# A two-layer model on eight cores: the own stages in the last block of preceding tokens, and parts of the set-up, in another order

## The chip, the cores and the metric

One Trainium2 chip; the program runs on all 8 of its cores, each with its own tokens and without any exchange. The metric is the device time of one launch, in microseconds of the slowest core. Of the kernel before, three runs took 896.88, 890.77 and 939.96 us: median 896.88.

## The reference

The input `x` is 2 sequences of 2048 tokens by 256 features. Everything is float32.

```python
xn = _layernorm(x)
s = _L0_attn_ref(xn, ...)      # x + mamba(layer_norm(x)), then x + mlp(layer_norm(x))
g = _silu(_L0_ffn_ref(xn, w_gate, w_up, w_down))   # gated MLP, inputs and weights rounded to FP4 in blocks of 16
x = x + s * g
xn = _layernorm(x)
s = _L1_attn_ref(xn, ...)      # attention over the batch of 2, 16 heads of 16
g = _silu(_L1_ffn_ref(xn, ...))                    # six quantized linears with low-rank additions, three norms
x = x + s * g
```

The part that ties tokens together is the Mamba layer: a convolution of 4 taps, `dt = softplus(...)`, and for each of 512 channels and 16 states the recurrence

```python
dA = jnp.exp(dt_t[..., None] * A)
h = dA * h + dt_t[..., None] * B_t[:, None, :] * x_t[..., None]
y = jnp.sum(h * C_t[:, None, :], axis=-1)
```

The FP4 weights are three: w_gate, w_up (704 by 256 each) and w_down (256 by 704). For each block of 16 the kernel takes the largest magnitude, derives a scale and its reciprocal, divides, rounds and multiplies by the scale.

## The kernel before, in words

Each core owns 256 tokens of each sequence. It needs the state `h` that the tokens before its own leave behind, and no other core tells it. So each core computes that state itself from the preceding tokens: it takes up to 1792 of them per sequence, in 8 **blocks** of 448 (4 for each sequence), padded with zeros where a core has fewer real ones, so that all cores do the same work. The state is a sum over tokens of decay times drive. Each block has 32 **steps**, s = 0 to 31: step s works on state n = s // 2 and on two of the four channel groups. In a step

- ScalarE (`act_decay`, line 845) writes two decays exp(later x A) into two of three PSUM banks;
- GpSimd (`pool_wb`, line 765) makes drive times a row of B, 128 x 896, into one of eight buffers `pwb`; the row comes by DMA from DRAM, spread over the partitions, into one of three buffers `pbrow` (SP, line 694). For every fourth n VectorE makes both products of the pair itself (line 965), from a row that TensorE spreads (`pe_row`, line 706, "wide");
- VectorE (`dve_state`, line 974) multiplies decay and product and adds up, two instructions a step, and counts in `b_used`. `steps_used(n)` is the wait for n steps.

Ahead of a block's steps stand its **front** stages: norm statistics, `xhat`, transposes, `u`, convolution with silu (`xc`), `xp` (rows B and C and dt's rank 16), `dt` with a softplus of abs, exp, ln and cor on ScalarE and relu on VectorE, four `sum`s on TensorE (line 889), on VectorE four scans `later` (line 951) and products `w` (line 956). For block k + 1 they are threaded between the steps of block k by written places; for block 0 they are in the set-up.

**The set-up** loads weights and constants, makes block 0's front, rounds the three FP4 weights on VectorE (`scale`, `rounded`, lines 2323 to 2347), transposes them in 14 `turn`s on TensorE (line 2273) that ScalarE copies out (line 2186), and folds the low-rank pairs: GpSimd scales the dequantized weights in two halves (`lora_scaled`, line 2148), TensorE makes six products `fold` (line 2258) and VectorE adds each (`fold_added`, line 2355, `add0` to `add5`). turn0 to 3 belong to w_gate, 4 to 7 to w_up, 8 to 13 to w_down. Turns and folds use the four PSUM banks in which the decays are made later, so ScalarE's first decay waits for `add5`; each turn or fold waits for the one four before it to be copied or added.

**The own stages** are those of the core's own 256 + 256 tokens, in two chunks of 128 per sequence. Each engine has a written order of them: `PE_TAIL`, `ACT_TAIL`, `DVE_TAIL`, `POOL_TAIL`, `SP_TAIL`; a name with ' is of chunk 1. A bar in these texts stands for the next step of block 7, the last block of preceding tokens, so that the stages up to the last bar run between its steps, right after the step that they stand behind, and the rest runs when all steps are over (`own_ready`). In the kernel before, stages placed at step 31 count to the rest. Early stages of chunk 0:

- SP: `load` (the own tokens), `wr` (rows B and C to DRAM; it waits for ScalarE's copy `xp`).
- VectorE: `f` (statistics), `conv0` and `conv1` (taps 1 to 3 of four channel groups), `xscale` (FP4 scale of the input), `lg` and `dt` (parts of softplus).
- GpSimd: `fa` and `fb` (ten small instructions of the norm; wait for `f`), `log1` and `log2` (softplus, wait for `lg`), `wx` (dt times xc, waits for `dt`).
- ScalarE: `xn`, `xhf` (norms; wait for `fb`), `u`, `tap0` to `tap3`, the silus `xc0`, `z0`, `z1`, `xc1` (another function table), `xp`, `dt0`, `dt1`, `dtexp`, `dtln`.
- TensorE: `uT`, `xi0` to `xi3`, `z0`, `z1`, `xp`, `dt0`, `dt1`. Its order in block 7 is given by the wide rows: ahead of a wide row go the own stages whose step is lower than the row's place.

Three things set the order around these stages. First, each engine issues in its own order, so a stage that waits holds up all that is behind it. Second, every engine but SP has a group of waits (`before`, from `early_at` on) ahead of its first own stage: for the front of block 7 and for all steps up to block 7. It stands after step 1 of block 7. Third, SP waits for the same at n = 2 and issues its own stages between the row loads at the n given by `min(step // 2 + 1, 15)`.

After the steps VectorE sums the parts of the state (line 2400), and the own phase begins: SP loads `rows0` (line 1967), GpSimd makes `xin`, `arg` (line 1606), `fix0`, `drive0` (line 1579), ScalarE `first` and the decays of the own recurrence, VectorE scans (line 1807).

Of the kernel before, what the change touches and what calls it, by code (L numbers as in the profile page):

```python
# [29 lines left out]
DG = DI // P  # L30
# [88 lines left out]
    | | | | | | | xn xhf | u | tap0 tap1 | tap2 | | tap3 | | | xc0 z0 z1 xc1 | | | xp | | | | | dt0 | dt1 dtexp dtln  # L119
    | | | | | | | | first exp0a exp0b xq exp1a out0a exp1b out0b exp2a g00 out1a out1b g01 exp2b exp3a out2a exp3b  # L120
    g10 g11 out2b out3a exp4a out3b exp4b exp5a xn' out4a xhf' out4b exp5b usave exp6a out5a exp6b u' out5b exp7a
    out6a out6b exp7b exp8a tap0' tap1' out7a exp8b z0' tap2' tap3' xc0' out7b z1' xc1' exp9a out8a exp9b out8b xp'
    exp10a hq0 out9a out9b exp10b dt0' exp11a out10a exp11b dt1' dtexp' hq1 out10b out11a exp12a exp12b out11b exp13a
    hq2 out12a exp13b out12b dtln' exp14a out13a first' exp14b out13b exp15a out14a exp15b gatem out14b out15a exp0a'
    exp0b' xq' yg0 yg1 out15b out0a' exp1a' out0b' exp1b' exp2a' g00' g01' out1a' exp2b' out1b' exp3a' out2a' exp3b'
    g10' out2b' opn g11' exp4a' out3a' exp4b' u2 out3b' out4a' exp5a' exp5b' f10 f11 out4b' f12 f13 out5a' exp6a'
    usave' out5b' exp6b' exp7a' out6a' out6b' exp7b' exp8a' out7a' exp8b' hn out7b' out8a' exp9a' xn1 exp9b' out8b'
    exp10a' kv b0n out9a' out9b' exp10b' exp11a' hq0' out10a' exp11b' b0g aexp v1 hq1' out10b' out11a' exp12a'
# [116 lines left out]
def program(nc, x, x_before, real, ln1_g, ln1_b, in_proj_w, conv_w, conv_b, x_proj_w, dt_proj_w, dt_proj_b, A_log, Dskip,  # L245
# [3 lines left out]
    with ctx:  # L249
# [1849 lines left out]
        with nc.Block() as block:  # L2099
# [79 lines left out]
            def _(act):  # L2179
# [29 lines left out]
                for name, k in SET_UP_ACT:  # L2209
# [13 lines left out]
                    if (name, k) == ("dt2", 0):  # L2223
                        turns(4, 8)
# [234 lines left out]
```

## Time and profile before

| | us |
|---|---|
| median of three runs | 896.88 (890.77 to 939.96) |
| the profiled execution | 893.36 |
| its span, slowest core (core 0) | 891.6 |
| spans of the other cores | 878.4 to 887.6 |
| busy on core 0: TensorE, VectorE | 674.0 (76%), 697.4 (78%) |
| busy on core 0: ScalarE, GpSimd | 612.2 (69%), 573.4 (64%) |
| DMA | 50.05 MB, mean 56 GB/s |

The span runs from the first to the last instruction of a core; the profiled execution's time is that of the launch around it. On the page PE is TensorE, PEld its weight loads, DVE VectorE, ACT ScalarE, POOL GpSimd, SP SyncE, a name with q the engine's sequencer. A row of the order of time is: start and length in us, engine, line, operation, output<-inputs, shapes, xcount of merged instructions, and in brackets the idle time before the first of them with what ended it. A merged row's length runs from the first start to the last end, waits inside included.

### The profile page before, as it was taken

What the parts mean: (1) busy time and instruction counts of PE and PEld (TensorE: products, weight loads), DVE (VectorE), ACT (ScalarE), POOL (GpSimd) and SP (SyncE); (2) the same over time, 40 slices, a digit from 0 to 9 for tenths busy, and PEclk for the clock granted to TensorE, in tenths of its full rate; (3) what the DMA queues carried; (4) which work ended last, traced back from release to release, by engine and by line L of the source; (5) the groups of instructions that cost most, each with busy time, mean ns of one, the idle gap of its engine ahead of it and who ended that gap; (6) DMA issues with size and microseconds to landing.
All of it is one profiled execution on the core that took longest, in us unless ns stands there. A gap on an engine that the chain in (4) does not pass through costs nothing. (4 is left out here: it accounts for less than half of the span.)

```text
span 891.6 us, 9064 instructions; the slowest of 8 cores (878.4 to 891.6 us)
## 1 busy us (share of the span) xinstructions
PE 674.0 (76%) x2039; PEld 368.6 (41%) x2039; DVE 697.4 (78%) x1721; ACT 612.2 (69%) x1172; POOL 573.4 (64%) x401
## 2 busy tenths in 40 slices
PE   5988996888979979889789751440447687578997
PEld 2444442433434424334244220310335565456765
DVE  4994867688978979889799898666799998878245
ACT  2173577499798898997997976676456767366435
POOL 2233767598598787786878875938664875473122
PEclk9986896896988969979889695665677599879999
DMA  7610216227334122221231211110211111101000
GB/s 165 186 54 22 57 38 157 50 52 195 52 60 77 32 53 57 49 42 42 51 44 47 58 32 43 32 41 12 71 48 48 49 48 37 59 24 37 1 0 25
DMA packets 42908, 50.05 MB, mean 56 GB/s; under 512 B 10392, under 2 KB 37460, under 8 KB 42853
## 3 DMA queue, kind: packets, MB, share of 16 engines
q1 hardware_dynamic: 41782, 49.47, 23.6%
q8 instruction: 17, 0.28, 0.1%
q14 instruction: 37, 0.30, 0.1%
q10 hardware_dynamic: 1072, 0.00, 0.1%
HBM read 48.64 MB, written 0.82 MB: 55 GB/s over the span
## 5 line engine op out<-in xcount | busy, mean ns | idle before, releaser
L765 POOL TENSOR_TENSOR pwb<-pdrive,pbrow 128x896 f32<-128x896 f32 x192 | 395.0, 2090 | 121.8 <-DVE pwb L974 46.5
L845 ACT ACTIVATE y_ps<-plater,aneg 128x448 f32<-128x448 f32 x342 | 207.0, 622 | 89.0 <-DVE pwb L974 66.5
L974 DVE SCALAR_TENSOR_TENSOR pwb<-y_ps,pwb 128x448 f32<-128x448 f32 x342 | 203.7, 619 | 45.7 <-ACT y_ps L845 32.7
L869 PE MATMUL bank<-pu,pconv 128*128 128x448 f32 x384 | 152.7, 553 | 0.0
L974 DVE SCALAR_TENSOR_TENSOR pwb<-unit,pwb 128x448 f32<-128x448 f32 x170 | 105.4, 620 | 31.7 <-ACT unit L845 24.9
L845 ACT ACTIVATE unit<-plater,aneg 128x448 f32<-128x448 f32 x170 | 105.6, 621 | 22.1 <-DVE pwb L974 22.0
L869 PEld LDWEIGHTS bank<-pu,pconv 128*128 128x128 f32 x384 | 73.9, 194 | 77.1 <-issue 76.3
L1579 POOL TENSOR_TENSOR drive<-wx,rows 128x1024 f32<-128x1024 f32 x32 | 75.5, 2361 | 40.9 <-DVE unit L1807 35.8
L1807 DVE TENSOR_TENSOR_SCAN unit<-unit,drive 128x512 f32<-128x512 f32 x64 | 76.3, 1220 | 13.1 <-ACT unit L1312 9.9
L965 DVE TENSOR_TENSOR pwb<-pdrive,unit 128x896 f32<-128x896 f32 x64 | 66.5, 1081 | 5.8 <-issue 5.8
L706 PE MATMUL unit<-pxp,ident 16*128 16x448 f32 x64 | 39.7, 705 | 41.5 <-DVE pwb L965 39.9
L1064 PE MATMUL y_ps<-ident,hc 128*128 128x128 f32 x256 | 41.0, 317 | 20.0 <-DVE hc L1815 20.0
L1312 ACT ACTIVATE unit<-dt,aneg 128x254 f32<-128x254 f32 x128 | 54.6, 465 | 0.8
L889 PE MATMUL bank<-psoft,ident 128*128 128x448 f32 x96 | 50.8, 614 | 0.0
L869 PE MATMUL unit<-pu,pconv 128*128 128x448 f32 x128 | 49.5, 539 | 0.0
L1064 PEld LDWEIGHTS y_ps<-ident,hc 128*128 128x128 f32 x256 | 35.2, 165 | 28.1 <-DVE hc L1815 24.8
L1815 DVE TENSOR_TENSOR hc<-unit,rows 128x512 f32<-128x512 f32 x64 | 42.8, 683 | 0.9
L880 PE MATMUL bank<-pxp,w_dt 16*128 16x448 f32 x48 | 32.4, 808 | 13.3 <-DVE pxp L933 13.2
L1321 ACT ACTIVATE carry<-unit 128x4 f32<-128x4 f32 x61 | 9.5, 169 | 46.9 <-DVE unit L1823 46.8
L889 PE MATMUL bank<-pdrive,ident 128*128 128x448 f32 x48 | 30.0, 714 | 12.4 <-ACT psoft L830 12.4
L706 PEld LDWEIGHTS unit<-pxp,ident 16*128 16x128 f32 x64 | 11.2, 217 | 65.6 <-issue 62.9
L869 PEld LDWEIGHTS unit<-pu,pconv 128*128 128x128 f32 x128 | 24.1, 189 | 24.2 <-issue 24.2
(373 smaller groups left out, 1237.6 us busy)
## 6 DMA issues: line engine op xcount, KB each, us to landing
pbrow<-before_rows SPq DMA_DIRECT2D x96, 224.0 KB, 4.1
rows<-rows_scratch SPq DMA_DIRECT2D x32, 256.0 KB, 3.3
px<-in_before_dram SPq DMA_DIRECT2D x13, 448.0 KB
w_f<-in_L_attn_ffn_w_dram SPq DMA_DIRECT2D x2, 1024.0 KB
w_l<-in_L_ffn_qweights_dram SPq DMA_DIRECT2D x1, 1536.0 KB, 7.8
lora_scale<-in_L_ffn_scales_dram SPq DMA_DIRECT2D x2, 768.0 KB, 12.0
w_in<-in_L_attn_in_proj_w_dram SPq DMA_DIRECT2D x2, 512.0 KB
w_qkv<-attn_in_proj_weight_dram SPq DMA_DIRECT2D x1, 768.0 KB
```

What stands on the lines that cost most here:

```text
L706: nc.tensor.matmul(pwide[:, 0:BLK], ident[0:NS, n:n + 1].to_broadcast([NS, P]), pxp[k % 2][0:NS, :], start=True, stop=True).then_inc(b_pe, 1)
L765: nc.gpsimd.tensor_tensor(dst, w, row, ALU.mult).then_inc(b_wb_pool, 1)
L845: nc.scalar.activation(pdecay[q % NDEC][:, 0:BLK], plater[k % 2][:, g, 0:BLK], ACT.Exp, scale=aneg[:, g, n:n + 1]).then_inc(b_decay, 1)
L869: last = t.matmul(pbank[name, k][:, 0:BLK], pconv[:, j, tap, g * P:(g + 1) * P], pu[:, j, NTAP - 1 - tap:NTAP - 1 - tap + BLK], start=(j = ...
L889: last = t.matmul(pbank[f"dt{g}", k][:, 0:BLK], one[:, :], part, start=(n == 0), stop=(n == 3))
L965: v.tensor_tensor(*wb_operands(both), ALU.mult).then_inc(b_wb_dve, 1)
L974: v.scalar_tensor_tensor(pwb[s % NWB][:, j, :], pdecay[(2 * s + j) % NDEC][:, 0:BLK], 1.0, pwb[s % NWB][:, j, :], ALU.mult, ALU.mult, accu ...
L1064: last = t.matmul(y_ps[j][:, g * P:(g + 1) * P], hc[n % NPROD][:, g * B + j, :], ident[:, :], start=False, stop=(n == NS - 1), is_transpos ...
L1312: last = a_.activation(u[:, k * TOK:(k + 1) * TOK].rearrange("p (b t) -> p b t", b=B)[:, :, 1:TC], dt[p][:, g, :].rearrange("p (b t) -> p ...
L1579: g_.tensor_tensor(drive[n % 2][:, :, :].rearrange("p (g b) t -> p g b t", b=B), wx[p][:, :, :].rearrange("p g (b t) -> p g b t", b=B), ro ...
L1807: v.tensor_tensor_scan(u[:, :], u[:, :], d, 0.0, ALU.mult, ALU.add).then_inc(S["scan_done"], 1)
L1815: v.tensor_tensor(hc[n % NPROD][:, 4 * half:4 * half + 4, :].rearrange("p (g b) t -> p g b t", b=B), unit_of(ch, n, half)[:, :].rearrange( ...
```

## The change

In block 7 the own stages get other steps (the number is the step behind which a stage stands):

| engine | before | after |
|---|---|---|
| SP | load 2, wr 18 | load 3, wr 31 |
| VectorE | f 2, conv0 8, conv1 11, xscale 23, lg 23, dt 26 | f 1, conv0 12, xscale 13, conv1 15, lg 25, dt 31 |
| GpSimd | fa 3, fb 4, log1 26, log2 26, wx 27 | fa 9, fb 9, log1 30, log2 30, wx 31, arg 31 |
| ScalarE | xn 6, xhf 6, u 7, tap0 8, tap1 8, tap2 9, tap3 11, xc0 z0 z1 xc1 14, xp 17, dt0 22, dt1 23, dtexp 23, dtln 23 | xn 8, xhf 8, u 9, tap0 12, tap1 12, tap2 13, tap3 15, xc0 z0 z1 xc1 17, xp 20, dt0 22, dt1 23, dtexp 24, dtln 25, first 31 |
| TensorE | uT 6, xi0 to xi3 8, z0 11, z1 14, xp 17, dt0 20, dt1 22 | uT 5, xi0 to xi2 6, xi3 z0 z1 12, xp 13, dt0 20, dt1 20 |

The order of each engine's rest stays; `arg` goes ahead of `xin` and `first` into the block. Stages at step 31 now count to the block. The group of waits stands ahead of the first own stage of each engine, wherever that is. SP no longer waits at n = 2 for the steps up to block 7; its stages past n = 15, which is `wr`, go out behind the last row load and there the group of waits stands. The table load that stood ahead of `dtexp` stands behind `xc1`.

In the set-up TensorE makes the sums ahead of turn8 to turn13 and of all folds; VectorE threads the third weight between xp, the relus and the first two scans and makes all folds' adds at the end; ScalarE copies turn4 to turn7 ahead of `power` and no longer ahead of `dt2`; GpSimd's two scalings no longer wait for the third weight.

```diff
@@ own_steps
-        elif step < NSTEP - 1:
+        elif step < NSTEP:
@@ before_sp
                     if n == 2 and k == NBLK - 1:
-                        sp.wait_ge(*marked("w3", k))
-                        sp.wait_ge(*steps_used(k * NSTEP))
-                    while n >= 2 and k == NBLK - 1 and todo and min(todo[0][2] // NPAIR + 1, NS - 1) <= n:
+                        sp.wait_ge(*marked("xT", k))
+                    while n >= 2 and k == NBLK - 1 and todo and todo[0][2] // NPAIR + 1 <= n:
                         sp_step(sp, *todo.pop(0)[:2])
...
+            sp.wait_ge(*marked("w3", NBLK - 1))
+            sp.wait_ge(*steps_used((NBLK - 1) * NSTEP))
+            for name, ch, _ in todo:
+                sp_step(sp, name, ch)
@@ before
-            early_at = (NBLK - 1) * NSTEP + EARLY_FROM
...
-                if k >= early_at:
-                    if k == early_at:
+                while todo and todo[0][2] <= k - (NBLK - 1) * NSTEP:
+                    if len(todo) == len(early):
                         eng.wait_ge(*marked("w3", NBLK - 1))
                         eng.wait_ge(*steps_used((NBLK - 1) * NSTEP))
...
-                    while todo and todo[0][2] <= k - (NBLK - 1) * NSTEP:
-                        own(eng, *todo.pop(0)[:2])
+                    own(eng, *todo.pop(0)[:2])
@@ act_step
                 a_.activation(xm, xm, ACT.Silu).then_inc(S["xc_ready"], 1)
+                if m == 1:
+                    a_.preload_act_table_set("natural_log_exp_and_others")
...
-                a_.preload_act_table_set("natural_log_exp_and_others")
                 act.wait_ge(*at("dt_act", ch))
@@ set-up, GpSimd
-                pool.wait_ge(w_out_done, out_of("out2"))
                 lora_scaled(0)
                 lora_scaled(1)
@@ set-up, ScalarE
                     if name == "power":
+                        turns(4, 8)
...
-                    if (name, k) == ("dt2", 0):
-                        turns(4, 8)
@@ set-up, TensorE
                     if name == "sum0":
-                        turns(4, N_TURNS)
-                    if name == "sum2":
-                        pe.wait_ge(lora_in, 16 * (len(load_lora) + 2))
-                        for i in range(4):
-                            fold(i)
+                        turns(4, 8)
                     pe_front(pe, name, k)
-                fold(4)
-                fold(5)
+                turns(8, N_TURNS)
+                pe.wait_ge(lora_in, 16 * (len(load_lora) + 2))
+                for i in range(NLIN):
+                    fold(i)
@@ set-up, VectorE (scale and rounded are cut into widest, scale, divided, marks, rounded, times_scale)
-                scale(2)
+                widest(2)
                 dve_front(dve, "xp", 0)
+                scale(2)
+                divided(2)
+                dve_front(dve, "relu0", 0)
+                dve_front(dve, "relu1", 0)
+                marks(2)
+                dve_front(dve, "relu2", 0)
+                dve_front(dve, "relu3", 0)
                 rounded(2)
-                for g in range(DG):
-                    dve_front(dve, f"relu{g}", 0)
+                dve_front(dve, "later0", 0)
+                dve_front(dve, "w0", 0)
+                times_scale(2)
+                dve_front(dve, "later1", 0)
+                dve_front(dve, "w1", 0)
                 dve_stats(dve, 3)
-                for i in range(2):
-                    dve_front(dve, f"later{i}", 0)
-                    dve_front(dve, f"w{i}", 0)
-                for i in range(3):
-                    fold_added(i)
                 for g in (2, 3):
                     dve_front(dve, f"later{g}", 0)
                     dve_front(dve, f"w{g}", 0)
-                for i in range(3, NLIN):
+                for i in range(NLIN):
                     fold_added(i)
```

## Rows read from the trace of the kernel before

**Rows 1.** The spans of the cores: the core that ends last.

```profile
core 0: 891.6 us, clock 0.833
```

**Rows 2.** The decays' line: ns min/median/max, then first and last start, core 0.

```profile
L845 ACT ACTIVATE y_ps<-plater,aneg x342: 612/619/648, 96.1 to 624.5; 128x448 f32<-128x448 f32 x171
```

**Rows 3.** Windows of core 0: stretch, length, busy PE PEld DVE ACT POOL, clock, DMA.

```profile
480.70:545.30 64.60, 39.30 (x83) 15.58 (x81) 58.56 (x176) 56.60 (x101) 51.14 (x25) 0.79 0.18 39
545.30:627.10 81.80, 21.48 (x50) 11.37 (x50) 54.59 (x160) 52.51 (x91) 54.74 (x35) 0.58 0.13 35
627.10:891.60 264.50, 194.87 (x887) 149.02 (x887) 196.34 (x367) 149.59 (x342) 134.85 (x135) 0.84 0.12 38
```

**Rows 4.** Order of time on ScalarE in the set-up: start, length, instruction, [idle before].

```profile
63.75 0.56 ACT L830 ACTIVATE psoft<-psoft 128x448 f32<-128x448 f32 x1
...
96.12 1.19 ACT L845 ACTIVATE y_ps<-plater,aneg 128x448 f32<-128x448 f32 x2 [22.35 <-DVE w_l L2355]
```

**Rows 5.** Order of time on TensorE in the set-up.

```profile
73.14 1.70 PE L889 MATMUL bank<-pdrive,ident 128*128 128x448 f32 x2
...
78.64 0.92 PE L889 MATMUL unit<-pdrive,ident 128*128 128x448 f32 x2
...
81.74 1.13 PE L2258 MATMUL y_ps<-w_out,w_qkv 32*128 32x256 f32 x4
...
92.53 1.12 PE L2258 MATMUL y_ps<-w_out,w_qkv 32*128 32x256 f32 x4
```

**Rows 6.** A window inside sum0, columns as in rows 3.

```profile
74.00:78.00 4.00, 4.00 (x7) 1.91 (x6) 0.00 (x0) 0.00 (x0) 0.00 (x0) 0.50 0.01 2
```

**Rows 7.** Order of time on VectorE in the set-up.

```profile
78.85 1.08 DVE L951 TENSOR_TENSOR_SCAN plater<-pones,bank 128x448 f32<-128x448 f32 x1 [7.82 <-issue]
...
94.17 1.27 DVE L2355 TENSOR_TENSOR w_l<-w_l,y_ps 128x512 f32<-128x512 f32 x2
95.36 0.68 DVE L2355 TENSOR_TENSOR w_l<-w_l,unit 128x512 f32<-128x512 f32 x1
```

**Rows 8.** Order of time on GpSimd in the set-up.

```profile
42.13 0.20 POOL L743 TENSOR_TENSOR psm<-pmv,psm 113x8 f32<-113x8 f32 x1
...
48.42 2.25 POOL L743 TENSOR_TENSOR psm<-psm 113x8 f32<-113x8 f32 x1
...
67.01 6.83 POOL L2148 TENSOR_TENSOR w_l<-w_l,lora_scale 128x1536 f32<-128x1536 f32 x2 [6.73 <-DVE down_raw L2347]
```

**Rows 9.** Order of time on VectorE in block 7.

```profile
545.27 0.62 DVE L974 SCALAR_TENSOR_TENSOR pwb<-y_ps,pwb 128x448 f32<-128x448 f32 x1
...
547.45 2.08 DVE L965 TENSOR_TENSOR pwb<-pdrive,unit 128x896 f32<-128x896 f32 x2
...
587.07 0.62 DVE L974 SCALAR_TENSOR_TENSOR pwb<-y_ps,pwb 128x448 f32<-128x448 f32 x1 [4.55 <-ACT y_ps L845]
...
605.87 1.61 DVE L312 TENSOR_SCALAR x_rcp<-x_rcp 128x32 f32<-128x32 f32 x1
...
626.44 0.62 DVE L974 SCALAR_TENSOR_TENSOR pwb<-y_ps,pwb 128x448 f32<-128x448 f32 x1
```

**Rows 10.** Order of time on GpSimd in block 7 and the hand-over.

```profile
551.82 0.19 POOL L1616 TENSOR_TENSOR f_sm<-f_mv,epsc 128x2 f32<-128x2 f32 x1 [10.56 <-DVE f_mv L1709]
...
595.20 12.25 POOL L765 TENSOR_TENSOR pwb<-pdrive,pbrow 128x896 f32<-128x896 f32 x6 [15.52 <-DMA pbrow<-before_rows]
...
632.50 2.34 POOL L1579 TENSOR_TENSOR drive<-wx,rows 128x1024 f32<-128x1024 f32 x1 [1.62 <-DMA rows<-rows_scratch]
```

**Rows 11.** Order of time on SP's queue in block 7 and the hand-over.

```profile
590.09 0.63 SPq L1974 DMA_DIRECT2D rows_scratch<-xps  x1
...
628.27 0.32 SPq L1967 DMA_DIRECT2D rows<-rows_scratch  x1
```

**Rows 12.** Order of time on ScalarE in block 7.

```profile
581.61 1.28 ACT L1360 ACT_TABLE_LOAD   x1
...
606.01 1.06 ACT L1397 ACTIVATE wx<-wide 128x1024 f32<-128x1024 f32 x1
```

More of the change, by code:

```diff
@@ L118 @@
 ACT_TAIL = """
[L119 to L128, printed above, removed]
@@ L129 @@
-    exp12b' h1 out11b' exp13a' hq2' out12a' exp13b' out12b' ctx exp14a' b1n out13a' out13b' exp14b' exp15a' out14a'
-    exp15b' b1g gatem' s1 yg0' yg1' u2' h2 f10' f11' f12' f13' xn1' b2n kv' b0g' v1' b2g
-    h1' aexp' gatec b1g' ctx' h2' gates b2g' gatec'
+    | | | | | | | | | xn xhf | u | | | tap0 tap1 | tap2 | | tap3 | | xc0 z0 z1 xc1 | | | xp | | dt0 | dt1 | dtexp |
+    dtln | | | | | | first | exp0a exp0b xq exp1a out0a exp1b out0b exp2a g00 out1a out1b g01 exp2b exp3a out2a
+    exp3b g10 g11 out2b out3a exp4a out3b exp4b exp5a xn' out4a xhf' out4b exp5b usave exp6a out5a exp6b u' out5b
@@ new lines @@
+    exp7a out6a out6b exp7b exp8a tap0' tap1' out7a exp8b z0' tap2' tap3' xc0' out7b z1' xc1' exp9a out8a exp9b
+    out8b xp' exp10a hq0 out9a out9b exp10b dt0' exp11a out10a exp11b dt1' dtexp' hq1 out10b out11a exp12a exp12b
+    out11b exp13a hq2 out12a exp13b out12b dtln' exp14a out13a first' exp14b out13b exp15a out14a exp15b gatem
+    out14b out15a exp0a' exp0b' xq' yg0 yg1 out15b out0a' exp1a' out0b' exp1b' exp2a' g00' g01' out1a' exp2b' out1b'
+    exp3a' out2a' exp3b' g10' out2b' opn g11' exp4a' out3a' exp4b' u2 out3b' out4a' exp5a' exp5b' f10 f11 out4b' f12
@@ L157 @@
+    drive11 xin' drive12 drive13 log1' log2' drive14 arg' drive15 wx' fix0' drive0' xout' drive1' drive2' drive3'
+    fix1' drive4' op drive5' s0b j0in' drive6' j0out' drive7' j1in' drive8' x1 drive9' drive10' j1out' diff hb0 b0
+    drive11' drive12' drive13' drive14' b1 drive15' hb1 op' s0b' hb2 x1' b2 hb0' diff' b0' b1' hb1' hb2' b2'
 """
 SP_TAIL = """
-    | | | load | | | | | | | | | | | | | | | | wr | | | | | | | | | | | | | rows0 load' rows2 rows1 rows3 rows4
+    | | | | load | | | | | | | | | | | | | | | | | | | | | | | | | | | | wr | rows0 load' rows2 rows1 rows3 rows4
@@ L186 @@
 SILU_AT = {1: 12, 2: 8, 3: 6, 4: 4, 5: 2, 6: 2, 7: 2}
-EARLY_FROM = 1
 def there(chunk):
@@ L2369, in _ @@
                 dve.wait_ge(gate_in, 16)
-                scale(0)
-                rounded(0)
+                for step in (widest, scale, divided, marks, rounded, times_scale):
+                    step(0)
                 dve_stats(dve, 1)
```

79 lines of the change are left out of this document (45 added, 34 removed).

## The prediction

> **What bounds the kernel now.** I read the spans of the cores first, then long windows of core 0, which ends last, then each engine's order of time in the two places that the change touches. Decays run from 96.1 to 624.5 us [rows 1, 2]. The windows show no engine full in any phase [rows 3]: time goes where engines wait for each other. One block of 32 steps takes 64.6 us in block 6 (480.7 to 545.3) and 81.8 us in block 7 (545.3 to 627.1), although VectorE is busy 58.6 us in the first and 54.6 us in the second [rows 3]. So block 7 holds 27.2 us of idle VectorE against 6.0. That is the larger of the two places; the other is the set-up, where ScalarE sits idle 22.35 us before the first decay at 96.12 [rows 4].
>
> **Set-up, part by part.** TensorE starts sum0 at 73.14, because six transposes of the third weight stand ahead of it. Sum0's last input, cor0, starts at 63.75 on ScalarE and takes 0.56: it is there at 64.3 [rows 4, 5]. In the new order only turn4 to turn7 stand ahead of sum0 (2.6 us of TensorE, from about 61), so sum0 starts at 64.3. Sum0 took 5.5 us (73.14 to 78.64), sum1 3.1 us (78.64 to 81.74) [rows 5]: the granted clock was 0.50, the 1.2 GHz level, from 74 to 78 [rows 6] and the upper level after. TensorE idles some 2 us ahead of 64.3, so I take the same: 5.5 + 3 x 3.1 = 14.8, and sum3 ends at 79.1. Sum0 has four pairs of matmuls, the first three 1.5 us apart at the lower level; bounds are therefore 24 us for all four sums (88.3) and 12.2 (76.5). The four w_u copies on ScalarE go behind cor3, so the later cor's come 1.4 us earlier and never hold a sum.
>
> Then the six transposes, 2.9 us now and mostly at the lower level, take 1.5; folds 0 to 3 take 2.6 as now: 83.2. Folds 4 and 5 behind their adds 1.1 and the last add 0.7 [rows 7]: 85.0. VectorE's way is about as long: w3 ended 1.7 us after sum3, whose end is the start of the folds at 92.53 [rows 5, 7]; six adds instead of three after w3 make 3.7: 84.5. Now the last add ends at 96.04 [rows 7]. That is 11.0 less.
>
> VectorE's moved work (divide, marks, rounding and scale of the third weight) is the same 11 us in another order; it goes into waits such as the 7.82 us ahead of the first scan [rows 7]. Costed at nothing; its cover is sum0 to sum3, and what of it passes sum3's end falls on w3.
>
> GpSimd's two products of 1536 columns lose their wait for the third weight and start near 60.3 instead of 67.01 [rows 8]. They are needed by the first add only, at 81, so they gain nothing, but now they run beside VectorE's divide and marks. Beside such work a GpSimd product of 8 columns took 2.25 us, alone 0.20 [rows 8]; and a VectorE instruction on 32 columns took 1.61 us beside GpSimd [rows 9], its twins on more columns 0.2. So a meeting costs up to one instruction of the other, at most 3.4 us per product: between 0 and 6.8 us, of which later0 has no slack to take any. I take 2, as the first product starts in a gap and little of the second meets a long instruction. The Trainium skill ("SBUF — State Buffer", SBUF: two separate sides) says that VectorE and GpSimd lock their shared port pair for a whole instruction while the loser fully blocks, VectorE instructions with two SBUF inputs included. By that rule, which speaks against this edit, VectorE pays the 6.8 us in full and the set-up gains 4.2. In kind the trace agrees: 0.20 against 2.25 us.
>
> Set-up: 11 - 2 = **9 us**, bounds 0 (all sums at the lower level) and 13. Every engine's first step, block 1's first convolution and its row loads wait for the last add or for what follows it, so blocks 0 to 6 move as one and keep this.
>
> **Block 7.** Its steps are t0 to t31. A step is 1.09 us on VectorE (four instructions from 545.27 to 547.45), a pair of its own products 2.0 [rows 9], a GpSimd product 2.05. What costs 27 us now: (1) GpSimd, else up to eight slots ahead, stops after t1 at 541.3 for the group of waits and then for f, 10.56 us, so VectorE waits for it from t4 on. (2) SP stands at wr until xp is copied, issues it at 590.09, and five row loads stand behind it: GpSimd idles 15.52 us for a row [rows 10, 11]. (3) log1, log2 and wx, 7.05 us of GpSimd, stand ahead of t28. (4) Two table loads and four silus from 581.61 leave VectorE 4.55 idle [rows 9, 12]; a third load comes ahead of dtexp.
>
> The walk, in before's times. GpSimd goes on at 542.0, when t28 of block 6 is used; t4 to t9 end at 554.4, fa and fb (3.4) at 557.8. Rows are there, as SP waits neither at n = 2 nor at wr. VectorE: t0, t1, f (1.0), a pair, t2 to t8, end 558.1. ScalarE: xn and xhf (2.1) after fb end at 559.9, uT 1.1, u 1.0: 562.3. VectorE idles 2.4; its t12 ends at 566.9. Three xi took 5.2 us; tap1 ends at 567.3, conv0 (2.5) at 569.5. t13, xscale (1.5 alone, 2.9 when met by GpSimd), t14, t15: 574.7; conv1 577.2, t17 579.4, pair 581.4. The silus run from 578.4 to 583.4, z1 among them behind 3.8 us of TensorE; t18 can start at 584.0: 2.6 idle. t22 ends at 589.5. dt0, dt1, dtexp, dtln are 5.0 us of ScalarE, one step apart (dtexp and dtln 1.06 each [rows 12]), one table load fewer; they cost VectorE 4.0: t25 ends at 596.8, lg at 597.4, pair and t26 to t30 at 604.9. GpSimd beside that: log1, log2 597.4 to 602.2, t31's product 604.3, just in time. **t31 ends at 606.0** instead of 627.06 [rows 9]: 21.1 less. Late next is the chain dtexp, lg, log1, log2, t31.
>
> The hand-over gets longer. dt (1.2) now follows t31 and ends at 607.2, the carry sums at 608.4. SP's rows0 was issued at 628.27 and let GpSimd's first drive start at 632.50 [rows 10, 11], 4.2 later: now 612.6. GpSimd's own way, wx 2.4, arg 0.6, xin 1.1, fix 0.4 from 607.2, ends at 611.7, hidden by that load. wr (0.6 us on SP) goes out after the last row load, long before rows0. First drive 612.6 instead of 632.5: **19.9 us**. Bounds: all of ScalarE's own pieces hidden, 24; all from xn to dtln exposed and the own VectorE pieces met by GpSimd, 14.
>
> The own phase (264.5 us [rows 3]) keeps its order. Sum: 891.6 - 9 - 19.9 = 862.7; the profiled execution was 1.8 above its span (893.36), so 864.4. The median of the three runs is 3.5 above that execution; three runs don't tell how much of it stays, I add half: **866**.
>
> **Rivals.**
> - The set-up gain goes (0.15). TensorE stays at 1.2 GHz through the sums, or the port meetings are paid in full. For: the clock stood at 0.50 up to sum0's end [rows 6]. Against: it rose within the sums. 891.6 - 20 - 2 = 869.6, about 873. By the rule of the Trainium skill ("SBUF — State Buffer", SBUF: two separate sides) alone it would be 871: 4.2 instead of 9 for the set-up.
> - Block 7 gains half (0.15). The chains fb, xn, uT, u and dtexp to t31 have no slack in the walk; each late us shows. 891.6 - 9 - 10 = 872.6, about 876.
> - Both (0.07): 881.6, about 885.
> - Slower (0.03): log1 and log2 stand on GpSimd ahead of t31's product, and the block can't end before them. From lg's end to t31's end it is 8.6 us (4.7 + 2.1 + 1.1 and small waits). lg is expected at 597.4. With no set-up gain the kernel is slower once lg ends past 618.5, by 2% past 636. Place of such a delay: dt0 and dt1 stand on TensorE behind wide13, which waits for VectorE's products of the pair before. For: wide13 waited 5.56 us there. Against: that is far from 20. Price at lg = 640: about 919.
> - It does nothing: left out; the waits named above are in lines that go.
>
> The forecast has 0.60. The range 857 to 880 leaves out the double loss, the slow case and the far ends of the others. About 2% (18 us) is what a measurement of this kernel can tell from no change: below 879 faster 0.88, within 2% 0.09, slower 0.03.
>
> **What would show it.** Sum0 at 64 us, GpSimd's two products from 60, first decay at 85 to 89. In block 7 no wait of GpSimd for a row, none of VectorE for GpSimd but near t31, length 61 to 66 us; first drive some 29 us earlier. It is wrong if ScalarE's own pieces leave VectorE idle over 12 us, if GpSimd's log1 waits for lg past 600 (before's times), or if the own phase changes length by over 5 us.

## The result

The kernel after took 867.35 us (median of four runs, 862.29 to 873.69), the kernel before beside it 897.5 us. The ratio of the runs compared is 0.9707, 95% interval 0.9649 to 0.9766. The forecast said 866, range 857 to 880. As a gain it said 31 us; the ratio makes it 26.

The profiled execution of after took 868.83 us. The span line and the busy line of its page, and the span of core 3, the slowest:

```profile
span 867.0 us, 9063 instructions; the slowest of 8 cores (855.1 to 867.0 us)
PE 679.5 (78%) x2039; PEld 373.7 (43%) x2039; DVE 702.3 (81%) x1721; ACT 610.4 (70%) x1170; POOL 574.5 (66%) x401
```

```profile
core 3: 867.0 us, clock 0.833
```

The work is nearly the same, VectorE's share has risen to 81% because the span is shorter. The 24.6 us between 891.6 [rows 1] and 867.0 lie mainly in two places, the set-up and block 7. The next table is worked out from the order of time of every core: the mean over the 8 cores of where the first decay starts, of the time from there to VectorE's first own pair of block 7, from there to the end of t31, on to GpSimd's first own drive product (the hand-over), and on to the end.

| kernel | first decay | blocks 0-6 | block 7 | hand-over | own phase | mean span |
|---|---|---|---|---|---|---|
| before | 94.3 | 449.2 | 78.9 | 5.0 | 256.6 | 884.0 |
| after | 85.9 | 451.1 | 59.5 | 6.4 | 259.2 | 862.1 |
| after, second profile (a0) | 85.1 | 449.6 | 59.4 | 5.8 | 257.4 | 857.3 |

(`f`, 1.0 us, lies inside block 7 in before and ahead of the pair in after: a full us of blocks 0-6 is only counted elsewhere. Counted from t0 to the end of t31, with `f` inside in both, block 7 took 81.0 us in before and 62.6 in after and in a0, 18.4 less. Of the runs below, e2, e4 and e6 have `f` inside as before has.)

In the profiled executions of e3 to e6 and e8 to e10 some or all cores had a lower granted clock over long stretches, so their whole times are not used, and the set-up is read there only on cores that had 1.00 between 40 and 50 us, as after has, and not 0.81.

**The set-up of after**, order of time of TensorE, core 3 (start, length, line, what, [idle before]). Rows 5 and 6 answer to it:

```profile
63.99 1.86 PE L894 MATMUL bank<-pdrive,ident 128*128 128x448 f32 x2 [0.32 <-ACT psoft L835]
65.64 1.70 PE L894 MATMUL bank<-psoft,ident 128*128 128x448 f32 x2
67.14 1.23 PE L894 MATMUL bank<-plater,ident 128*128 128x448 f32 x2
...
77.23 0.91 PE L894 MATMUL bank<-psoft,ident 128*128 128x448 f32 x2
...
79.52 1.13 PE L2259 MATMUL y_ps<-w_out,w_qkv 32*128 32x256 f32 x4
...
83.38 1.02 PE L2259 MATMUL unit<-w_out,w_qkv 32*128 32x256 f32 x4
```

Sum0 starts 9.2 us earlier than in before, now released by ScalarE's cor and not by a weight. VectorE and the first decay in the same stretch [rows 4, 7, 8]:

```profile
62.24 1.75 DVE L2346 TENSOR_SCALAR mark<-down_raw 128x1408 int32<-128x1408 int32 x1
64.02 4.01 DVE L2348 TENSOR_SCALAR mark<-mark 128x1408 f32<-128x1408 f32 x1
...
81.16 0.60 DVE L961 TENSOR_TENSOR pdrive<-bank,pxc 128x448 f32<-128x448 f32 x1
...
84.67 0.68 DVE L2371 TENSOR_TENSOR w_l<-w_l,unit 128x512 f32<-128x512 f32 x1
```

```profile
59.80 7.49 POOL L2151 TENSOR_TENSOR w_l<-w_l,lora_scale 128x1536 f32<-128x1536 f32 x2
```

```profile
85.43 1.20 ACT L850 ACTIVATE y_ps<-plater,aneg 128x448 f32<-128x448 f32 x2 [5.30 <-issue]
```

The two `mark` instructions meet GpSimd's two products (59.80 to 67.29); the second ends 0.74 us behind them. The last add ends at 85.35, the first decay starts at 85.43 instead of 96.12. From the second relu to the last add VectorE has no wait left; the window (columns as in rows 3) has it busy for 23.61 of 23.72 us:

```profile
61.63:85.35 23.72, 22.45 (x82) 13.54 (x81) 23.61 (x34) 11.56 (x29) 10.80 (x5) 0.86 0.15 49
```

**Windows of after**, core 3: block 6, block 7 from t0 to the end of t31, the rest. Columns as in rows 3:

```profile
472.70:535.40 62.70, 35.66 (x78) 14.22 (x76) 57.17 (x170) 55.30 (x99) 52.77 (x27) 0.81 0.24 53
535.40:598.10 62.70, 20.62 (x50) 10.36 (x50) 53.15 (x160) 50.38 (x90) 49.62 (x33) 0.64 0.09 30
598.10:867.00 268.90, 204.47 (x887) 155.97 (x887) 198.93 (x368) 149.03 (x341) 137.67 (x136) 0.79 0.15 37
```

Block 7 now takes as long as block 6. VectorE's idle time in it fell from 27.2 us [rows 3] to 9.6. These are the waits that are left on VectorE, in order of time, and the last step:

```profile
551.21 0.62 DVE L979 SCALAR_TENSOR_TENSOR pwb<-y_ps,pwb 128x448 f32<-128x448 f32 x1 [3.01 <-ACT y_ps L850]
...
575.77 0.62 DVE L979 SCALAR_TENSOR_TENSOR pwb<-y_ps,pwb 128x448 f32<-128x448 f32 x1 [2.54 <-ACT y_ps L850]
...
583.08 0.62 DVE L979 SCALAR_TENSOR_TENSOR pwb<-unit,pwb 128x448 f32<-128x448 f32 x1 [1.39 <-ACT unit L850]
...
585.64 0.62 DVE L979 SCALAR_TENSOR_TENSOR pwb<-y_ps,pwb 128x448 f32<-128x448 f32 x1 [1.38 <-ACT y_ps L850]
...
587.71 0.62 DVE L979 SCALAR_TENSOR_TENSOR pwb<-y_ps,pwb 128x448 f32<-128x448 f32 x1 [0.89 <-ACT y_ps L850]
...
597.39 0.62 DVE L979 SCALAR_TENSOR_TENSOR pwb<-y_ps,pwb 128x448 f32<-128x448 f32 x1
```

All of them name ScalarE: behind xn and xhf, behind the silus and their table loads, ahead of t23, t24 and t25 behind dt0, dt1 and dtexp. None names GpSimd. GpSimd itself [rows 10]:

```profile
544.65 0.18 POOL L1619 TENSOR_TENSOR f_sm<-f_mv,epsc 128x2 f32<-128x2 f32 x1
...
592.00 2.35 POOL L1649 TENSOR_TENSOR wide<-wide,dt 128x1024 f32<-128x1024 f32 x1
594.32 2.08 POOL L770 TENSOR_TENSOR pwb<-pdrive,pbrow 128x896 f32<-128x896 f32 x1
...
606.46 2.34 POOL L1582 TENSOR_TENSOR drive<-wx,rows 128x1024 f32<-128x1024 f32 x1 [3.03 <-DMA rows<-rows_scratch]
```

and SP's queue [rows 11]:

```profile
578.90 0.63 SPq L1977 DMA_DIRECT2D rows_scratch<-xps  x1
600.30 0.33 SPq L1970 DMA_DIRECT2D rows<-rows_scratch  x1
```

`fa` comes without a wait (10.56 before), no product waits for a row (15.52 before), t31's product ends at 596.40 and t31's first instruction starts at 596.84: just in time. The first drive comes 26.0 us earlier than at 632.50.

### The profile page after: what moved, and what is told of

Read it like the earlier page. It is cut to its first block, busy times and chain, and to the rows that moved or that the text cites. A ratio compares the mean times of both kernels' runs of the same rounds, so it can differ in the third digit from the quotient of the medians.

```text
span 867.0 us, 9063 instructions; the slowest of 8 cores (855.1 to 867.0 us)
## 1 busy us (share of the span) xinstructions
PE 679.5 (78%) x2039; PEld 373.7 (43%) x2039; DVE 702.3 (81%) x1721; ACT 610.4 (70%) x1170; POOL 574.5 (66%) x401
## 4 chain that ended last, share of the span: by engine, by line
DVE 29%; PE 28%; ACT 23%; issue 14%; POOL 3%; DMA 3%; SPq 0%; DVEq 0%; ACTq 0%; POOLq 0%
PE bank L874 8%; DVE pwb L979 8%; ACT y_ps L850 7%; DVE unit L1810 5%; PE bank L894 4%; ACT unit L850 4%; DVE pwb L970 3%; DVE hc L1818 2%; PE bank L1030 2%; PE unit L874 2%; PE y_ps L1030 1%; PE unit L894 1%; ACT pxc L809 1%; DVE pdrive L961 1%; ACT unit L1315 1%
## 5 line engine op out<-in xcount | busy, mean ns | idle before, releaser
L850 ACT ACTIVATE y_ps<-plater,aneg 128x448 f32<-128x448 f32 x342 | 206.9, 624 | 59.5 <-DVE pwb L979 54.1
L1067 PE MATMUL y_ps<-ident,hc 128*128 128x128 f32 x256 | 42.9, 329 | 14.1 <-DVE hc L1818 14.1
L1067 PEld LDWEIGHTS y_ps<-ident,hc 128*128 128x128 f32 x256 | 37.2, 170 | 22.0 <-DVE hc L1818 17.9
```

Of the source, the lines that this page charges most:

```text
L850: nc.scalar.activation(pdecay[q % NDEC][:, 0:BLK], plater[k % 2][:, g, 0:BLK], ACT.Exp, scale=aneg[:, g, n:n + 1]).then_inc(b_decay, 1)
L1067: last = t.matmul(y_ps[j][:, g * P:(g + 1) * P], hc[n % NPROD][:, g * B + j, :], ident[:, :], start=False, stop=(n == NS - 1), is_transpos ...
```

## The experiments

Beside a0, e1, e2 and e7 the kernel before took 889.3 us, beside e11 890.85.

**a0, the change once more.**

> The changed kernel unchanged, beside the others on the same chip. Both theories: about 30 us under the kernel before (27 to 31), first decay near 86 us, first drive near 603 us.

869.5 us, ratio 0.973 (0.9699 to 0.976). The result repeats: the two intervals overlap. The gain is 24 us by the ratio, under the 27 to 31 expected; the first decay came at 85.1 us and the first drive at 600.0 on average. The stages are in the table above.

**e1, the block alone; e2, the set-up alone.** e1 keeps the own stages' new orders and has the set-up's orders of before:

```diff
                     if name == "sum0":
-                        turns(4, 8)
+                        turns(4, N_TURNS)
+                    if name == "sum2":
+                        pe.wait_ge(lora_in, 16 * (len(load_lora) + 2))
+                        for i in range(4):
+                            fold(i)
                     pe_front(pe, name, k)
...
-                for step in (widest, scale, divided, marks, rounded, times_scale):
-                    step(0)
+                scale(0)
+                rounded(0)
```

> Only the block 7 part of the change; the set-up is that of the kernel before. Theory (the gains are separate and add): mean first decay over the cores stays at 94.3 us, block 7 from the first pair to the last step falls from 78.9 to 59.5 us, hand-over 6.4, total 17 to 20 us under the kernel before. Rival (block 7's gain needs GpSimd's and the rows' earlier start from the set-up): less than 14 us.

e2 is the change with the own stages' placing of before: its five `_TAIL` texts, its group of waits behind t1 and SP's waits.

> Only the set-up part; block 7 is that of the kernel before. Theory: mean first decay 86 us, blocks 0 to 6 and block 7 as before, 7 to 10 us under the kernel before. Rival (the steps of block 1 wait for something that does not start earlier, and eat the gain): first decay at 86 us but the time within 4 us of before.

| | time | ratio (95%) | first decay | blocks 0-6 | block 7 | hand-over | own phase |
|---|---|---|---|---|---|---|---|
| e1 | 878.75 | 0.9876 (0.9831 to 0.9922) | 94.2 | 450.5 | 59.4 | 5.9 | 257.9 |
| e2 | 882.11 | 0.9922 (0.9899 to 0.9944) | 85.5 | 449.0 | 78.6 | 4.7 | 256.8 |

By stage the two halves are clean: e1 has before's first decay and after's block 7, e2 the reverse, and nothing of either is found in the other's stage. In the whole time e1 gained 11 us and e2 7 us (1 - ratio, times 889.3), each by itself less than 2%. By its whole time e1 missed the theory's 17 to 20 and lies on the rival's side (under 14), by its block 7 on the theory's; what the rival gave as the reason, that block 7 needs the set-up's earlier start, is not so. The sum, 18 us, stands against a0's 24. The intervals (4 us each way for e1) leave room for most of that; the mean spans, 16.0 and 9.4 under before's, make 25.4, against 21.9 and 26.7 in the two profiles of the change. So the halves add up by stage; whether the slowest core sees all of it is not settled by these runs.

**e3, `wr` back behind step 18 on SP's queue**, ahead of five row loads:

```diff
 SP_TAIL = """
-    | | | | load | | | ... | wr | rows0 load' rows2
+    | | | | load | | | | | | | | | | | | | | | wr | ... | rows0 load' rows2
```

> The changed kernel with SP's wr at step 18 again (n = 10), so that six row loads stand behind it until ScalarE's xp. Theory (SP's queue was the larger loss): GpSimd waits some 13 us for a row, block 7 from the first pair to the last step 67 to 71 us instead of 59.5. Rival (GpSimd's eight slots hide it, the loss was the group of waits): under 63 us.

Block 7 took 69.2 us on core 0 and 69.3 on core 1, 9.7 more. SP's queue, GpSimd and VectorE of core 0, in that order:

```profile
574.37 0.63 SPq L1976 DMA_DIRECT2D rows_scratch<-xps  x1
575.05 12.07 SPq L694 DMA_DIRECT2D pbrow<-before_rows  x5
```

```profile
578.59 18.83 POOL L769 TENSOR_TENSOR pwb<-pdrive,pbrow 128x896 f32<-128x896 f32 x9 [20.52 <-DMA pbrow<-before_rows]
```

```profile
580.69 0.62 DVE L978 SCALAR_TENSOR_TENSOR pwb<-unit,pwb 128x448 f32<-128x448 f32 x1 [7.04 <-POOL pwb L769]
...
604.21 0.62 DVE L978 SCALAR_TENSOR_TENSOR pwb<-y_ps,pwb 128x448 f32<-128x448 f32 x1 [3.33 <-POOL pwb L769]
```

One small store that waits for ScalarE holds five row loads; GpSimd stands 20.5 us, VectorE uses up the finished products and then waits 7.04, is paced by GpSimd (0.86 ahead of each of five steps) and waits 3.33 again behind log1 and log2. The theory's range was 67 to 71, with 13 us of waiting for a row.

**e4, GpSimd's waits back early**: `f` behind t2, `fa` behind t3, `fb` behind t4, as in before.

```diff
-    | | f | | | ...
+    | | | f | | ...
-    | | | | | | | | | | fa fb | | ...
+    | | | | fa | fb | | ...
```

> The changed kernel with fa and fb at 3 and 4 and f at 2 again, so that GpSimd meets the group of waits after step 3 (it has no product at 2 and 3). Theory: GpSimd idles 9 to 11 us ahead of fa, but xn and xhf do not wait for it, and block 7 grows by 2 to 5 us (61.5 to 64.5). Rival (this wait was the larger loss): 67 us or more.

67.7 us on seven of the cores: 8.2 more, on the rival's side. The theory had put 2 to 5 on it. With `f` counted in both, from t0 to the end of t31, it is 69.9 against 62.6, 7.3 more. (Core 0 took 70.4: there `x_scl`, one instruction of xscale, took 5.80 us.) GpSimd and VectorE of core 1:

```profile
540.93 0.19 POOL L1617 TENSOR_TENSOR f_sm<-f_mv,epsc 128x2 f32<-128x2 f32 x1 [10.56 <-DVE f_mv L1710]
...
544.77 0.62 DVE L977 SCALAR_TENSOR_TENSOR pwb<-y_ps,pwb 128x448 f32<-128x448 f32 x1 [3.04 <-POOL pwb L768]
...
548.41 0.62 DVE L977 SCALAR_TENSOR_TENSOR pwb<-unit,pwb 128x448 f32<-128x448 f32 x1 [2.47 <-POOL pwb L768]
...
550.45 0.62 DVE L977 SCALAR_TENSOR_TENSOR pwb<-y_ps,pwb 128x448 f32<-128x448 f32 x1 [0.85 <-POOL pwb L768]
```

The 10.56 us are the same as in before [rows 10]. They eat GpSimd's lead, and since a product (2.04 us apart) takes nearly twice a step of VectorE (1.09), the lead doesn't come back: VectorE waits for each product until its next own pair.

**e6, both back.**

> The changed kernel with both taken back: wr at 18, fa and fb at 3 and 4, f at 2. Theory (each makes the other dearer, because the lead that GpSimd loses first is missing when the rows stop): more than the sum of the two single growths, 71 to 76 us for block 7. Rival (they overlap): not more than the larger of the two alone.

78.2 and 78.0 us on cores 0 and 1: 18.6 more; from t0 to the end of t31 it is 80.3 against 62.6, 17.7 more, where e3 (72.4, 9.8 more) and e4 (7.3 more) make 17.1. The two losses add, slightly more than fully; the theory's 71 to 76 was too low. 78.1 is also 0.8 short of before's 78.9. So of the 18.4 us that block 7 lost from t0 to the end of t31, these two repairs hold 17.7; with both taken back, the other new places (log1 and log2, dt, xscale) are worth 0.8 us together. That is not what each would cost alone: in e3 and e6 VectorE still waits 3.33 and 3.35 us behind log1 and log2, and no run puts only these two back.

**e8, only the group of waits early.** GpSimd waits behind t1 for all reads of block 6; `fa` and `fb` stay at 10.

```diff
                 step(eng, k)
+                if engine == "pool" and k == (NBLK - 1) * NSTEP + 1:
+                    eng.wait_ge(*steps_used((NBLK - 1) * NSTEP))
```

> The changed kernel, but GpSimd waits right behind step t1 of block 7 for the whole of block 6 (all of its steps read, its rows' buffers free) before it goes on; fa and fb stay where the change has them. It splits the 8.2 us that the two early waits of e4 cost block 7 (67.7 against 59.5). Theory: the wait for block 6's last reads is the small part, since GpSimd is held only until VectorE has gone through t0, while the wait for f's statistics, which VectorE makes between t1 and the pair, holds it 10.6 us: block 7 60 to 62, time 25 to 28 us under the kernel before. Rival: the wait for the block before is itself what lets GpSimd's lead over VectorE run out: block 7 66 or more, and moving fa and fb alone would have given little.

62.6 us on every core: 3.1 more, just above the theory's 60 to 62 and far from the rival's 66. But it is not paid where the theory had it. GpSimd and VectorE of core 6, in order of time:

```profile
545.15 12.28 POOL L770 TENSOR_TENSOR pwb<-pdrive,pbrow 128x896 f32<-128x896 f32 x6 [4.17 <-DVE pwb L979]
...
557.38 0.21 POOL L1621 TENSOR_TENSOR f_sm<-f_mv,epsc 128x2 f32<-128x2 f32 x1
```

```profile
563.96 0.62 DVE L979 SCALAR_TENSOR_TENSOR pwb<-y_ps,pwb 128x448 f32<-128x448 f32 x1 [6.17 <-ACT y_ps L850]
```

No VectorE step waits for GpSimd. The held GpSimd starts `fa` 9.3 us behind VectorE's pair (548.12) instead of 6.1 (544.65 less 538.53), ScalarE waits for `fb` ahead of xn in front of its decays, and VectorE's wait for ScalarE grows from 3.01 to 6.17: by the 3.1 us. In e4 `fa` and `fb` come early and xn does not wait for them, so these 3.1 us are no share of e4's loss. What e8 shows of it is that the group of waits alone (4.17 us of GpSimd) makes no step of VectorE wait for a product; in e4, where the wait for `f` and the ten instructions stand early too, six steps do. No run splits these two.

**e7, the softplus chain one step earlier.** xp, dt0, dt1, dtexp and dtln on ScalarE and `lg` one step earlier, log1 and log2 two steps earlier, `dt` at 30 instead of 32.

```diff
-    ... xc0 z0 z1 xc1 | | | xp | | dt0 | dt1 | dtexp |
-    dtln | | | | | | first
+    ... xc0 z0 z1 xc1 | | xp | | dt0 | dt1 | dtexp |
+    dtln | | | | | | | first
-    ... conv1 | | | | | | | | | | lg | | | | | | dt | xround
+    ... conv1 | | | | | | | | | lg | | | | | | dt | | xround
```

> The changed kernel with the chain in block 7 earlier: on ScalarE xp at 19, dt0, dt1, dtexp, dtln at 21 to 24; on VectorE lg at 24 and dt at 30; on GpSimd log1 and log2 behind step 28. Theory (the hand-over is longer only because dt follows the last step): hand-over 1.2 us shorter than in the changed kernel, block 7 the same with dt inside (60.7), total within 1 us of it. Rival (ScalarE's own pieces have no slack earlier either): block 7 longer by 1.2 us or more, total the same or worse.

Ratio 0.9761 (0.9729 to 0.9794) beside a0's 0.973, no difference that the intervals show. The hand-over fell to 4.8 us, 1.1 less than a0's, but block 7 rose to 63.0, 3.5 more instead of the theory's 1.2: the rival. VectorE and GpSimd of core 0:

```profile
593.50 0.62 DVE L976 SCALAR_TENSOR_TENSOR pwb<-y_ps,pwb 128x448 f32<-128x448 f32 x1 [0.86 <-POOL pwb L767]
...
594.59 2.00 DVE L1855 TENSOR_TENSOR dt<-wide 128x1024 f32<-128x1024 f32 x1
```

```profile
584.60 2.35 POOL L1641 TENSOR_TENSOR wide<-wx,wide 128x1024 f32<-128x1024 f32 x1 [6.73 <-DVE wide L1850]
```

GpSimd was asked for log1 before `lg` was there and stood 6.73 us (4.06 in after), and its three last products came behind it; `dt` took 2.00 us inside the block where it takes 1.22 behind it.

**e5, GpSimd's products behind the third weight again.**

```diff
                 pool_front(pool, "real", 1)
+                pool.wait_ge(w_out_done, out_of("out2"))
                 lora_scaled(0)
```

> The changed kernel with GpSimd's wait for the third weight back ahead of its two products of 1536 columns. Theory (the port meetings stretch VectorE's two marks instructions from 1.8 to 5.8 us, but VectorE has slack there): marks back at 0.93 and 0.89 us, first decay within 0.5 us of the changed kernel or later, because the products now meet what comes behind. Rival (the meetings are on the path): first decay 2 to 4 us earlier.

VectorE and GpSimd of core 0:

```profile
62.19 0.88 DVE L2347 TENSOR_SCALAR mark<-down_raw 128x1408 int32<-128x1408 int32 x1
63.11 0.89 DVE L2349 TENSOR_SCALAR mark<-mark 128x1408 f32<-128x1408 f32 x1
64.91 0.69 DVE L946 TENSOR_SCALAR pdrive<-bank,dtb 128x448 f32<-128x448 f32 x1 [0.91 <-ACT psoft L819]
66.37 0.68 DVE L946 TENSOR_SCALAR pdrive<-bank,dtb 128x448 f32<-128x448 f32 x1 [0.77 <-ACT psoft L819]
...
80.32 0.69 DVE L2372 TENSOR_TENSOR w_l<-w_l,y_ps 128x512 f32<-128x512 f32 x1 [0.73 <-PE y_ps L2260]
...
83.89 0.69 DVE L2372 TENSOR_TENSOR w_l<-w_l,unit 128x512 f32<-128x512 f32 x1
```

```profile
73.37 6.82 POOL L2151 TENSOR_TENSOR w_l<-w_l,lora_scale 128x1536 f32<-128x1536 f32 x2 [13.05 <-DVE down_raw L2364]
```

The marks take 0.88 and 0.89 us without GpSimd beside them, against 1.75 and 4.01: the meeting costs VectorE 4.0 us. The first decay came at 84.7, 84.0, 84.8 and 85.4 us on cores 0 to 3 (those at 1.00), on average 1.2 us earlier than after's mean and 0.4 earlier than a0's. Cores of one run differ by up to 4 us there (84.05 to 87.90 in after), so the difference is hardly clear of the noise: by the means at most a third of the 4.0 us reaches the end. The rows show where the rest stays: without the meeting, relu2 and relu3 wait 0.91 and 0.77 us for ScalarE, and the adds wait 0.73 and twice some 0.2 for the folds; no scan of core 0 waits for a sum.

**e9, the third weight's turns and folds 0 to 3 ahead of sum2 and sum3** on TensorE, VectorE's order as changed.

```diff
+                    if name == "sum2":
+                        turns(8, N_TURNS)
+                        pe.wait_ge(lora_in, 16 * (len(load_lora) + 2))
+                        for i in range(4):
+                            fold(i)
                     pe_front(pe, name, k)
-                turns(8, N_TURNS)
...
-                for i in range(NLIN):
-                    fold(i)
+                fold(4)
+                fold(5)
```

> The changed kernel, but TensorE makes the third weight's turns and folds 0 to 3 ahead of sum2 and sum3, as in the kernel before, and folds 4 and 5 last; VectorE's order is the changed one. Theory (the set-up's gain is that the two last sums, 2 us each, and the scans behind them no longer wait for turns and folds): sum2 and sum3 come some 5 us later, scans 2 and 3 wait for them on VectorE ahead of the last adds, and the first decay comes 2 to 5 us later than the changed kernel's 85 to 86. Rival (VectorE's amount of work alone sets the first decay, the order on TensorE does not): first decay within 0.7 us of the changed kernel's.

On the four cores whose clock was 1.00 between 40 and 50 us the first decay came at 95.5 to 99.3 us, on average 97.6; such cores of e8 and e10, run with it, had 84.8 to 85.7. That is 12 us, not 2 to 5: more than the set-up's gain, 3.3 us later than in before. TensorE and VectorE of core 6, the last line ScalarE's:

```profile
75.03 2.07 PE L2259 MATMUL y_ps<-w_out,w_qkv 32*128 32x256 f32 x4
...
80.61 1.86 PE L894 MATMUL bank<-pdrive,ident 128*128 128x448 f32 x2
...
85.68 1.08 DVE L956 TENSOR_TENSOR_SCAN plater<-pones,bank 128x448 f32<-128x448 f32 x1 [9.48 <-issue]
...
95.49 1.19 ACT L850 ACTIVATE y_ps<-plater,aneg 128x448 f32<-128x448 f32 x2 [19.98 <-DVE w_l L2374]
```

Sum2 starts at 80.61 instead of 71.97 (core 3 of after), its scan waits 9.48 us for it, and the adds of folds 0 to 3, which stand behind the scans on VectorE, hold folds 4 and 5. The theory had left out that sum2 now also waits for the third weight itself: TensorE idles 4.30 us for it from 68.70 on, and after that its granted clock was 0.56 from 73.00 to 80.61 and 0.50 from 80.61 to 83.80, where after has 1.00 from 68.20 to 78.00.

**e10 and e11, one piece of after moved.** The trace of after holds a pair of waits that belong together. Between t13 and t14 VectorE makes xscale, 3.45 us from 561.01 to 564.46, and ScalarE stands for it:

```profile
565.11 0.64 ACT L850 ACTIVATE unit<-plater,aneg 128x448 f32<-128x448 f32 x1 [3.33 <-DVE pwb L979]
```

while VectorE waits 1.39 + 1.38 + 0.89 us for ScalarE later on. xscale's result is needed in the own phase only.

```diff
-    | | f | ... | conv0 | xscale | | conv1 | | | | | | | | | | lg
+    | | f | ... | conv0 | | | conv1 | | | | | | | xscale | | | lg
```

> The changed kernel with one piece moved: VectorE's xscale (3.5 us) is done behind step t22 of block 7 instead of behind t13. Where it stands now, ScalarE waits 3.33 us for VectorE (its decays' buffers are full) and VectorE waits 1.39 + 1.38 + 0.89 us for ScalarE's decays ahead of t23, t24 and t25. Theory (the two engines lose what the other's own pieces put between them, and a piece is free where its engine waits anyway): ScalarE's pieces come 3 us earlier, the three waits take xscale in, block 7 is 56.0 to 56.8 instead of 59.5, hand-over and own phase as they were, the whole 3 us under the changed kernel (30 us under the kernel before). Rival: the wait moves only (GpSimd's products or log1 and log2 come too late for the last steps): block 7 58.5 or more.

> The kernel of e10 (xscale behind step t22 of block 7) once more, for its whole time against the kernel before; in e10 block 7 took 56.7 us on every core, 2.8 less than the changed kernel's 59.5, but no undisturbed run stood beside it. Theory (the 2.8 us come off the end, as everything behind block 7 starts that much earlier): ratio to the kernel before 0.969 to 0.970 where the changed kernel had 0.9707 and 0.973, so 25 to 31 us under the kernel before. Rival (given back in the hand-over or the own phase, whose rows then come no earlier): ratio 0.973 or more with block 7 still at 56.7.

Block 7 took 56.7 us on every core of both (56.6 to 56.7 in e11): 2.8 less. In e11, core 3, VectorE with its last remaining wait of the three:

```profile
578.47 1.61 DVE L313 TENSOR_SCALAR x_rcp<-x_rcp 128x32 f32<-128x32 f32 x1
...
582.90 0.62 DVE L979 SCALAR_TENSOR_TENSOR pwb<-y_ps,pwb 128x448 f32<-128x448 f32 x1 [0.64 <-ACT y_ps L850]
```

The whole time of e11 was 865.8 us against 890.85, ratio 0.9716 (0.966 to 0.9772), between the theory's 0.969 to 0.970 and the rival's 0.973. Beside 0.9707 and 0.973 for the change, that shows no gain and excludes none: 2.8 us are 0.3%. Its own phase took 260.0 us on average, 0.8 more than in after and 2.6 more than in a0, at a granted clock of 0.79 to 0.87. So block 7 is shown to be 2.8 us shorter, a shorter kernel is not.

## Why the prediction held, and where it did not

| term | forecast (core 0) | measured, mean of the cores | core 3 of after less core 0 of before |
|---|---|---|---|
| set-up | -9 | -8.4 | -10.7 |
| blocks 0 to 6, to t0 | 0 | +1.0 | +0.8 |
| block 7, t0 to the end of t31 | -21.1 | -18.4 | -19.2 |
| hand-over | +1.2 | +1.4 | +3.0 |
| own phase | 0 | +2.6 | +1.5 |
| sum, of unrounded terms | -28.9 | -21.9 | -24.6 |

The profiled execution was forecast at 864.4 us and took 868.8, 4.4 more. That the median came within 1.4 us of the 866 is in part luck: 1.8 us had been added for it, and it came out 1.5 under the profiled execution.

**The set-up** was right in TensorE's part. Sum0 was put at 64.3 and came at 63.99, the end of sum3 at 79.1 and came at 78.1. The clock gave what had been taken: sum0's first two matmul pairs at the lower level (1.86 and 1.70 us; granted clock 0.50 from 63.99 to 67.00), the third between (1.23), all later ones at the upper (0.91, 0.92). The last add was put at 85.0 without the meeting and 87.0 with it, and came at 85.35. But it was VectorE and not TensorE that came last: the folds ended at 84.40, and w3 ended 3.6 us behind sum3 instead of 1.7. That 1.9 us is what the moved work, costed at nothing, and the meeting cost together; sum3's being 1.0 us early made up for part of it. e9 shows that the new order on TensorE is needed; what VectorE's new order adds by itself was not run.

**The meeting of VectorE and GpSimd** was the mis-sized term, twice. The forecast took 2 us off for it. It cost 3.9 us on the two marks, and 0.4 to 1.2 at the first decay, as e5 shows. Between core 3 of after and core 0 of e5 the 4.0 us on VectorE shrink to 2.2 at the first scan (72.34 against 70.17), 1.4 at the first add and 0.8 at the last. The slack lay in the relus, which else wait for ScalarE, and in the adds, which else wait for the folds; "later0 has no slack to take any" was half wrong. The rule of the Trainium skill ("SBUF — State Buffer", SBUF: two separate sides), that the one that comes second stands until the whole instruction of the other is over, describes the second mark well: it takes 0.89 us alone, and started at 64.02 it ended at 68.03, 0.74 behind the end of GpSimd's second product (67.29). By that rule as the prediction used it the set-up would have gained 4.2 us, an estimate; it gained 8.4, because what a meeting costs on an engine is not yet a cost of the path. Nor is the prediction's "up to one instruction of the other" a bound: on core 0 of e4 `x_scl`, 0.18 us with GpSimd idle, started at 563.51 and took 5.80 us beside products that come 2.04 us apart.

**Block 7.** The walk's waits were close: 2.4 expected and 3.01 found behind xn, 2.6 and 2.54 behind the silus, 4.0 and 1.39 + 1.38 + 0.89 = 3.66 at dt0 to dtexp; with 0.21 at one more step 9.4 in all, where 9.0 had been taken. The term that was mis-sized is xscale: 1.5 us "alone" went into the sum, it took 3.45 (0.79 and 1.60 for two instructions on 32 columns beside GpSimd; in e3, where GpSimd stands still, they take 0.18 each). With t0 laid on before's t0, conv1 ended at 578.9 instead of 577.2 and t31 at 607.9 instead of 606.0. xscale's 1.95 is as large as that whole difference of 1.9; the 0.4 of longer waits was won back elsewhere in the walk. The prediction had 1.5 and 2.9 to choose from and took the lower one, although GpSimd was expected busy there; both were too low. e3, e4 and e6 show that causes (1) and (2) hold 17.7 of the 18.4 us. The third, log1, log2 and wx ahead of t28, was named beside them; its new place is worth at most the 0.8 us that is left once (1) and (2) are back, and what it is worth alone was not run.

**The hand-over** came out as worked: dt behind t31, rows0 issued at 600.30 on core 3 right behind the carry sums. The first drive came 26.0 us earlier than on core 0 of before and 24.5 on the mean of the cores, where some 29 had been forecast. On core 3 it started 6.2 us behind that issue, where 4.2 had been taken; the hand-over took 8.5 us on core 3 and 7.9 on core 2 against 5.6 to 6.0 on the other six. These two also have the lowest clocks in the own phase (0.80 and 0.79), and they are the last to end. Why the load took longer there was not found.

**The own phase** was costed at nothing. In before, after, a0, e1, e2 and e7 most cores lie near one of three lengths: about 255.5 us at a granted clock of 0.87 to 0.89, 258.5 at 0.85 to 0.87, 260.5 at 0.79 to 0.85. Before had five cores of the first kind, after one. a0 (four of them) and e7 (seven of them) have the same order in the own phase as after, so that order alone doesn't set it; what chooses the length was not found.

**The rivals.** None of the losing ones came: the set-up kept 8.4 us of 9 and block 7 gained 18.4 of 21.1. The slower one needed the end of `lg` past 618.5 in before's times; it came at 599.4.

## What to carry to other kernels

Look for an instruction that waits for another engine and ask what stands behind it in its own queue: a 0.6 us store held five loads (9.7 us), ten small instructions and the waits ahead of them cost an engine its lead (7.3 us). An engine that is slower than its reader per item doesn't win a lost lead back, so its waits belong where its lead is no longer needed. And where engine A waits for B at one place and B for A at another, a piece of B's without a near reader, moved from the first place to the second, is nearly free (2.8 of 3.45 us).

## What the hardware showed

- A VectorE instruction from SBUF to SBUF with one input (mark, 128 x 1408) took 0.89 us alone and 4.01 beside a running GpSimd product; two-input ones on 128 x 1024 took 1.22 alone (dt behind t31) and 2.00 beside one (e7).
- Such a meeting costs small instructions most in proportion. `x_scl` on 32 columns took 0.18 us with GpSimd idle (e3), 0.79 in after, 1.20 in e11, 1.75 in e4, and 5.80 on core 0 of e4, where it outlasted three products in a row.
- With the same order of work the own phase took some 255.5, 258.5 or 260.5 us on single cores, the longer ones at a lower granted clock (0.79 to 0.87 against 0.87 to 0.89).
